# Records of a routed feed-forward layer turned by transposing transfers instead of by TensorE

**Profile.** The page is one execution under the profiler, slowest core; times in us unless marked ns, Lnnn a source line. Parts: engine busy times, 40 slices in busy tenths (PEclk is TensorE's granted clock), DMA queues, the critical chain, the costliest instruction groups (busy, mean ns, idle before and its releaser), DMA issues.

```text
span 952.9 us, 30634 instructions
## 1 busy us (share of the span) xinstructions
PE 887.9 (93%) x10701; PEld 784.0 (82%) x10701; DVE 694.3 (73%) x1833; ACT 627.8 (66%) x1236; POOL 416.0 (44%) x540
## 2 busy tenths in 40 slices
PE   3799999999999999999899699999999999999994
PEld 2688887887887878878777589899999999999993
DVE  4777787887887878789788577866666666666662
ACT  2688887888888878878877356445545545555551
POOL 5444446647547466486262532623223222222322
PEclk9899999999999999999999799999999999999998
DMA  5222122313223433253044862443323333333222
GB/s 141 75 80 82 46 90 76 99 60 113 77 68 105 134 120 106 99 169 118 20 147 144 323 226 47 103 88 53 53 47 53 50 50 53 48 52 53 42 30 23
DMA packets 61892, 84.82 MB, mean 89 GB/s; under 512 B 9872, under 2 KB 55312, under 8 KB 59568
## 3 DMA queue, kind: packets, MB, share of 16 engines
q1 hardware_dynamic: 47504, 64.26, 21.4%
q0 software_dynamic: 13296, 18.00, 11.2%
q10 hardware_dynamic: 944, 0.60, 0.2%
HBM read 49.86 MB, written 31.92 MB: 86 GB/s over the span
## 4 chain that ended last, share of the span: by engine, by line
PE 71%; issue 8%; ACT 8%; DVE 4%; POOL 3%; DMA 3%; SPq 0%; POOLq 0%; DVEq 0%; ACTq 0%
PE pv_ps L727 10%; PE gen L727 10%; PE u_ps L709 10%; PE s_ps L709 9%; PE gen L500 5%; PE gen L493 5%; PE s_ps L483 5%; ACT pt L825 2%; PE u_ps L471 2%; PE pv_ps L517 2%; DMA w2s_sb<-w2s 2%; PE gen L542 2%; ACT th L815 2%; PE gen L678 2%; PE gen L525 1%
## 5 line engine op out<-in xcount | busy, mean ns | idle before, releaser
L1565 POOL DMA_INDIRECT out<-yw,rb x71 | 110.3, 1553 | 267.3 <-DVE yw L1390 259.9
L926 ACT ACTIVATE h<-s_ps,b1t,inv 128x128 f32<-128x128 f32 x288 | 104.7, 470 | 87.7 <-PE s_ps L709 87.7
L926 ACT ACTIVATE h<-u_ps,b1t,inv 128x128 f32<-128x128 f32 x280 | 101.7, 473 | 91.7 <-PE u_ps L709 91.7
L1373 DVE TENSOR_SCALAR hs<-h,hsc 128x512 f16<-128x512 f32 x142 | 69.6, 490 | 117.8 <-ACT h L926 113.5
L825 ACT ACTIVATE pt<-gen,escale 128x512 f32<-128x512 f32 x128 | 86.9, 687 | 40.3 <-PE gen L500 38.8
L1375 DVE SCALAR_TENSOR_TENSOR hs<-h,hsc,hs 128x512 f16<-128x512 f32 x142 | 106.6, 751 | 5.1
L709 PE MATMUL s_ps<-xt,w1s 128*128 128x128 f16 x1728 | 104.7, 220 | 2.3 <-issue 2.2
L1515 POOL DMA_INDIRECT xrec<-rec,idx x64 | 77.5, 1210 | 59.9 <-DVE idx L1227 43.7
L709 PEld LDWEIGHTS s_ps<-xt,w1s 128*128 x1728 | 99.9, 99 | 3.0 <-issue 2.6
L727 PE MATMUL pv_ps<-w2s_sb,hs 128*128 x864 | 100.5, 273 | 0.5 <-SPq L379 0.5
L709 PE MATMUL u_ps<-xt,w1s 128*128 128x128 f16 x1680 | 100.5, 219 | 0.0
(11 more groups left out here) (251 smaller groups left out, 1733.1 us busy)
## 6 DMA issues: line engine op xcount, KB each, us to landing
wl<-L_ffn_W SPq DMA_DIRECT2D x16, 1024.0 KB, 5.7
rb<-xrec SPq DMA_DIRECT2D x71, 132.5 KB, 2.1
w2s<-wst SPq DMA_DIRECT2D x8, 1024.0 KB, 8.8
w2s_sb<-w2s SPq DMA_DIRECT2D x8, 1024.0 KB, 19.3
xin<-x SPq DMA_DIRECT2D x32, 128.0 KB, 3.5
cin<-ctx SPq DMA_DIRECT2D x32, 128.0 KB, 2.2
xres<-x SPq DMA_DIRECT2D x32, 128.0 KB, 2.2
out<-x SPq DMA_DIRECT2D x30, 128.0 KB, 2.0
```

Source lines behind the costliest of these rows:

```text
L926: ins = act.activation(h32[n % HBANKS][:, m % HB, :], hbank[n % HBANKS][:, o:o + SLOT], ACT.Gelu, scale=inv1[:, bass.ds(ex, 1)].bitcast(F3 ...
L1565: pool.indirect_dma_start(out[:, :], bass.IndirectOffsetOnAxis(ap=rb[j][:, D + NE:D + NE + 1], axis=0), yw[s % 2][:, :], None, compute_op= ...
```

**Starting point.**

| what | value |
|---|---|
| median of three runs | 962.46 us |
| the profiled execution, its time / its span | 954.67 us / 952.9 us |
| TensorE matmul busy | 887.9 us (93%) |
| VectorE busy | 694.3 us (73%) |
| ScalarE busy | 627.8 us (66%) |
| GpSimd busy | 416.0 us (44%) |
| hardware queue of SyncE | 47504 packets, 64.26 MB, 21.4% of 16 DMA engines' span |

**Task.**

```python
x = x + _L0_xattn_ref(_layernorm(x), ctx_1024, ctx_1024, ...)      # 16 heads of 16, bounded scores, softmax
x = x + _L0_ffn_ref(_layernorm(x), ...)

def _L0_ffn_ref(x, Wr, W1, b1, W2, b2):                             # D 256, H 1024, E 8, K 2
    probs = jax.nn.softmax(jnp.einsum('btd,de->bte', x, Wr), axis=-1)
    w, idx = jax.lax.top_k(probs, K)
    w = w / jnp.sum(w, axis=-1, keepdims=True)
    dispatch = jnp.sum(jax.nn.one_hot(idx, E) * w[..., None], axis=-2)
    h = gelu(jnp.einsum('btd,edh->ebth', x, W1) + b1[:, None, None, :])
    y = jnp.einsum('ebth,ehd->ebtd', h, W2) + b2[:, None, None, :]
    return jnp.einsum('ebtd,bte->btd', y, dispatch)
```

**Patch.**

`load_records` no longer loads the whole record. For each slot SyncE issues four transposing transfers, each of a 128x128 float16 block from DRAM straight to `xt`, and a fifth, plain one for the tail of the records (expert weights and token number, 9 words) to `rb`. There are ten `xt` buffers in place of two, and the rows of `xrec` grow from 265 to 272 words (1088 bytes). The turn on TensorE and the copy on VectorE are gone, and the first product waits for the five transfers. Before the second weights SyncE now loads three slots, not nine; the other six come one behind each of the first six weight loads.

```diff
-REC = D + NE + 1
+REC = 272
...
+    xrec_h = xrec_d.bitcast(F16)
...
                 row = sp.value_load(slot_row[0:1, s:s + 1], min_val=0, max_val=NE * REGION)
-                sp.dma_start(rb[j][:, :], xrec_d[bass.ds(row, SLOT), :]).then_inc(sig(f"ldrec{j}"), 16)
+                for part in range(2):
+                    for k in range(DC):
+                        o = (part * DC + k) * P
+                        sp.dma_start_transpose(xt[j][:, part, k, :], xrec_h[bass.ds(row, SLOT), o:o + P]).then_inc(sig(f"ldrec{j}"), 16)
+                sp.dma_start(rb[j][:, :], xrec_d[bass.ds(row, SLOT), D:D + NE + 1]).then_inc(sig(f"ldrec{j}"), 16)
...
-            for s in range(U - 1):
+            for s in range(3):
                 load_records(s)
             store_w2(NP - 1)
             sp.wait_ge(*at("pv3", NP))
             for e in range(NE - 1):
                 load_w2(e)
                 if e == 0:
                     sp.dma_start(b2s[:, :, :], b2.partition_broadcast(P)).then_inc(sig("ldb2"), 16)
+                if 3 + e < U - 1:
+                    load_records(3 + e)
...
-            def turn_records(s):
-                g = xt_bank[:, 0:2 * DC * SLOT // 2].bitcast(F16)
-                pe.wait_ge(*dma(f"ldrec{s % U}", s // U + 1))
...
-                for part in range(2 * DC):
-                    ins = pe.transpose(g[:, part * P:(part + 1) * P],
-                                       rb[s % U][:, :].bitcast(F16)[:, part * P:(part + 1) * P], id16[:, :])
-                ins.then_inc(sig("xtp"), 1)
...
             def first_product(s, ex):
                 for q in range(QS):
-                    pe.wait_ge(*at("xte", s + 1))
+                    pe.wait_ge(*dma(f"ldrec{s % U}", (2 * DC + 1) * (s // U + 1)))
...
-                            ins = pe.matmul(hbank[n % HBANKS][:, o:o + SLOT], w, xt[s % 2][:, xp, k, :],
+                            ins = pe.matmul(hbank[n % HBANKS][:, o:o + SLOT], w, xt[s % U][:, xp, k, :],
...
-            for s in range(3):
-                turn_records(s)
...
-                if s + 3 < NSLOT:
-                    turn_records(s + 3)
...
+                for b in range(2):
+                    dve.memset(rec[b][:, :, D + NE + 1:REC], 0)
...
-            def take_records(s):
-                dve.wait_ge(*at("xtp", s + 1))
-                if s >= 2:
-                    dve.wait_ge(*at("mm1", QS * (s - 1)))
-                dve.tensor_copy(xt[s % 2][:, :, :, :].rearrange("p s k t -> p (s k t)"),
-                                xt_bank[:, 0:2 * DC * SLOT // 2].bitcast(F16)).then_inc(sig("xte"), 1)
...
-        rb = [alloc(f, f"rb{i}", [P, REC], I32) for i in range(U)]
-        xt = [alloc(f, f"xt{i}", [P, 2, DC, SLOT], F16) for i in range(2)]
+        rb = [alloc(f, f"rb{i}", [P, NE + 1], I32) for i in range(U)]
+        xt = [alloc(f, f"xt{i}", [P, 2, DC, SLOT], F16) for i in range(U)]
```

More of the change, by code:

```diff
@@ L1389, in weigh @@
                     dve.wait_ge(*dma(f"add{(s - 2) % U}", (s - 2) // U + 1))
-                dve.tensor_scalar(yw[s % 2][:, :], yb[:, :], rb[j][:, D:D + NE].bitcast(F32)[:, bass.ds(ex, 1)],
+                dve.tensor_scalar(yw[s % 2][:, :], yb[:, :], rb[j][:, 0:NE].bitcast(F32)[:, bass.ds(ex, 1)],
                                   None, ALU.mult).then_inc(sig("yw"), 1)
@@ L1394, in vector_program @@
             heads_back(1, NP - 1)
-            take_records(0)
-            take_records(1)
             experts = [expert_of(dve, s) for s in range(2)]
             split_hidden(0, experts[0])
-            take_records(2)
             residual(1, NP - 1)
@@ L1402, in vector_program @@
             for s in range(NSLOT):
-                if s + 3 < NSLOT:
-                    take_records(s + 3)
                 if s == 0:
@@ L1564, in add @@
                     pool.wait_ge(*dma(f"add{(s - 1) % U}", (s - 1) // U + 1))
-                pool.indirect_dma_start(out[:, :], bass.IndirectOffsetOnAxis(ap=rb[j][:, D + NE:D + NE + 1], axis=0),
+                pool.indirect_dma_start(out[:, :], bass.IndirectOffsetOnAxis(ap=rb[j][:, NE:NE + 1], axis=0),
                                         yw[s % 2][:, :], None, compute_op=ALU.add).then_inc(sig(f"add{j}"), 16)
@@ L1594, in build @@
         hbank = [s_ps[:, 0, :], s_ps[:, 1, :], u_ps[:, 0:512], u_ps[:, 512:1024]]
-        xt_bank = gen[1]
         ybank = [pv_ps, gen[2]]
```

**Forecast.** The prediction took TensorE to bound the kernel at 5.52 us per steady slot; removing the turns saves 0.22 us in each of 68 slots, or 15 us, so 962.5 - 15 = 947.5 us, forecast as 947 us, range 936 to 990 us.

**Effect.** New time over old: 1.0918, so slower.

The changed kernel takes 1048.54 us (median of ten runs, 1045.19 to 1053.01) against 960.42 us for the kernel before (median of its ten runs, 954.14 to 963.64). The ratio is 1.0918, with a 95% interval of 1.0889 to 1.0946: slower by some 88 us. The profiled spans, 952.9 and 1047.0 us, differ by 94.1 us; the profiled execution of the kernel before (954.67 us) is one of its shortest, so differences between spans carry a few microseconds.

A forecast was written before the change was run, and what follows sets the result against it.

The forecast's parts named there:

- the assumed price of a transposing transfer on SyncE: On SyncE's queue: up to about 0.6 us of issue each, five transfers taking 2.8 us of a slot's 5.3 us.
- The range up to 990 us: Whole kernel: 936 to 990 us, the upper end allowing for transfers that just fail to keep up or delay second weights.
- The route to slower: Slots: transposing transfers one after another at over about 1.3 us each; at 2.1 us, some 1135 us; slower's chance 0.35.
- what the turns on TensorE were worth: Steady slots on TensorE: four turns, 0.22 us per slot, leave the chain; 68 slots bring 15 us.
- the copy on VectorE: Steady slots: the 0.42 us copy was off the chain, so its removal brings nothing by itself.
- the start: Start of the slots: TensorE's 9.1 us wait goes, but the second weights' 20.34 us transfer ends the chain; nothing counted.

**Why the prediction was wrong.**

- **What set the measured time.** SyncE's queue became the limit: from 518 to 1021 us the chain that ended last runs through it, where it had about 0% of the chain before. One transposing transfer of a 128x128 float16 block held it for 1.15 us (1.27 us from one to the next), and a slot needs four, one plain transfer and a register read: 6.74 us per slot on average, where TensorE's two products need 5.30 us. With the same transfers made plain, so that the blocks are not turned, and nothing else changed, the kernel took 946.6 us in place of 1048.5 us. With two of the four transposing transfers per slot left out, and TensorE's work kept in size, it took 947.5 us in one run.
- **The step that failed** is the assumed price of a transposing transfer on SyncE. The prediction said that no row showed it, took "up to about 0.6 us" of issue by leaning on a plain transfer's 0.34 us, and summed five to 2.8 us per slot. Measured: 1.15 us of hold and 6.74 us per slot. In a slot without longer holds (6.30 us) all else costs SyncE 6.30 - 4 x 1.27 = 1.22 us, where the prediction counted 0.34 us. So a spacing above about (5.52 - 1.22) / 4 = 1.08 us is enough to make a slot slower than the 5.52 us of before. The range up to 990 us stood on the same guess. The Trainium skill, in "VectorE: DVE Perf Modes", section "The three transpose paths", gives 1309 ns for a 128x128 bf16 transpose through the DMA crossbar. In this trace, for float16, the spacing of 1.27 us lies close to it; the time to landing is 2.4 us.
- **The route to slower was named.** The prediction set its threshold at "more than about 1.3 us each" for transfers run one after another, gave slower a chance of 0.35, and came to 1135 us by putting 2.1 us of landing time on each. The kernel was short of records already at 1.27 us, because the tail and the register read come on top. Landing was not the limit: a transposing transfer lands in 2.4 us, and the next is issued 1.27 us after it began.
- **Right: what the turns on TensorE were worth, the exact match by luck.** Sixty-eight turns of 0.22 us were forecast to bring 15 us, a slot of 5.30 us in place of 5.52 us. With plain transfers a slot took 5.30 us, and the stretch from the second product of slot 0 to the end fell from 399.8 to 384.9 us, which is 14.9 us. Two things that the sum left out about cancel in it: a wait of 2.0 us for VectorE's copy went away, and the first second product took 2.2 us longer behind a wait.
- **Wrong in the detail: the copy on VectorE.** The prediction said that its removal brings nothing in the slots, and put all 9.1 us of waits for it at the start. Of these, 2.0 us were one wait at 602.94 us, inside the slots.
- **Wrong in the detail: the start.** The prediction counted nothing there, since the second weights would land at the same time and TensorE would only wait longer for them; a late start stood only in its slower case, without a price. In fact SyncE is also the engine that releases the second weights, and that release stood behind the new transfers. The second product of slot 0 began at 583.8 us, not 553.1 us. With all four blocks kept for the first nine slots and two for the others the kernel took 967.1 us in one run: the late start costs 19.6 us (against 947.5 us) where nothing behind it is short, and four blocks in the later slots 81.4 us more. Even plain transfers moved this point to 560.4 us, so they cost 7 us there.
- **Not the number of packets.** The page after counts 107333 packets where it counted 61892, but the plain version with the same blocks counts 102792 and ran at TensorE's 5.30 us per slot. Cutting each transposing transfer in two gave 1416.5 us in one run, with an unchanged hold of 1.146 us, so between 64 and 128 rows the price belongs to the instruction.
- **What stays open.** Moving the second-weight loads ahead of the records gave 1053.4 us. The second product of slot 0 came only 4.7 us earlier, while SyncE's last transposing transfer and the end of the span both came 4.4 us later. So the end goes with SyncE, but what an earlier start would bring with SyncE's work unchanged wasn't measured. Why a transposing instruction holds the queue for 1.15 us no run shows.

**What to carry to other kernels.**

Work that leaves the limiting engine goes to a queue with a budget of its own. Add up the holds of its instructions per stage and compare with the limiting engine's time per stage, however idle the DMA engines look (busy for 31% of the time here). A hold whose price no row shows decides the sign when several of them must fit, so give the range both sides, or measure one such instruction first. Also ask what else that queue does: a semaphore that it raises for others comes late by everything put in front of it. The Trainium skill, in "DMA: Bandwidth & Descriptors", section "Silent corruption: two transposing streams in flight at once", says that transposing transfers of two queues in flight together can silently corrupt each other. No run here shows it; spreading these over a second queue wasn't tried.

**What the runs showed of the hardware that I had not expected.**

- A transposing transfer holds SyncE's queue for 1.15 us for 128 rows and 1.146 us for 64 rows of 128 float16 values; a plain one of the same 128x128 block holds it for 0.33 us. The Trainium skill, in "Advanced Engine Details and Errata", section "X-Bar Transpose (TRN2)", says that transposing transfers are as fast as regular ones. For blocks of 32 KB issued one by one these traces show otherwise, 1.15 us of hold against 0.33 us and 2.4 us to landing against 1.8 us, and the measurement decides.
- Right behind 8 MB of weight loads the same instruction is held longer: four took 11.97 us, with a maximum of 4973 ns for one, where four took 4.94 us in steady slots.
- Over 540 to 600 us, which holds the 33.4 us stall, TensorE's granted clock was 0.69 of 2.4 GHz, a mix of the levels of 1.2 and 2.4 GHz, and the first second product behind the stall took 5.28 us, about twice the usual 2.78 us. After a wait of 5.37 us a first product took 5.30 us in place of 2.84 us. The 1728 matmuls of all first products into `s_ps` were busy for 115.6 us, where they were busy for 104.9 us with plain transfers. As SyncE sets the pace of the slots, no run shows that this lengthens the kernel.
